# Fillers in the first twenty heads, and casts, gate splits and subtractions spread over heads, in an attention and expert kernel

## The edit

Up to head 19 there are four unread products instead of two. The query casts run one per head in heads 4 to 9, where heads 5 to 7 had two each. The gate split runs in five parts in heads 12 to 16. The subtractions on GpSimd wait for a count of score products besides the casts. Gathers 10 and 14 also wait until the gathers just ahead of them have landed, as gathers 4, 8 and 12 did already.

```diff
+FILLED = 20
...
-            def query_high(g):
+            def query_high(g, c):
...
+                cols_ = slice(g * 512, (g + 1) * 512)
                 dve.wait_ge(k_stored[g], 32)
-                for c in range(2):
-                    cols_ = slice(g * 512, (g + 1) * 512)
-                    dve.wait_ge(mixT_copied, 8 + 2 * g + c + 1)
-                    dve.tensor_copy(parts[:, 0, c, cols_], qT[:, c, cols_]).then_inc(q_high, 1)
+                dve.wait_ge(mixT_copied, 8 + 2 * g + c + 1)
+                dve.tensor_copy(parts[:, 0, c, cols_], qT[:, c, cols_]).then_inc(q_high, 1)
...
-            def split_gates():
+            def split_gates(part):
...
-                if 5 <= i < 8:
-                    query_high(i - 4)
-                if i == 14:
-                    split_gates()
-                if i == 15:
-                    dve.tensor_scalar(tc[:, 0:1], nl[:, 0:1], -0.5, None, ALU.mult)
-                    link(dve.tensor_scalar(tc[:, 4:9], tilen[:, 0:5], float(RING), float(RING), ALU.mult, ALU.add))
+                if 4 <= i < 10:
+                    query_high(1 + (i - 4) // 2, i % 2)
+                if 12 <= i < 17:
+                    split_gates(i - 12)
...
+                    wait(pool, qk_done, paced(j))
...
-            low_parts(kT, k_high, 1, 4, k_low)
-            low_parts(qT, q_high, 1, 4, q_low)
+            low_parts(kT, k_high, 1, 4, k_low, lambda j: j - 2)
+            low_parts(qT, q_high, 1, 4, q_low, lambda j: j + 5)
...
-                if n in (4, 8, 12):
+                if n in (4, 8, 10, 12, 14):
                     pool.wait_ge(gathered[(n - 1) % YG], ((n - 1) // YG + 1) * TOPK * 16)
...
-                spare(2 + i % 2, 2)
+                spare(2 + i % 2, 4 if i < FILLED else 2)
```

More of the change, by code:

```diff
@@ L585, in _ @@
             head_means(0)
-            query_high(0)
+            for c in range(2):
+                query_high(0, c)
             for c in range(2):
@@ L609, in _ @@
             dve.tensor_copy(MHL[64:, P:], r2[0:64, :]).then_inc(rows_done, 1)
-            def split_gates():
[L612 to L616, removed]
-                low = cmp8[0:2, :, :].rearrange("p e j -> p (e j)")
[L618 to L622, removed]
+            def split_gates(part):
+                low = cmp8[0:2, :, :].rearrange("p e j -> p (e j)")
+                if part == 0:
+                    dve.wait_ge(const_loaded, 11 * 16)
+                    link(dve.tensor_copy(wg0H[:, :, :], wg0[:, :, :]))
+                    link(dve.tensor_tensor(wg0L[:, :, :], wg0[:, :, :], f32(wg0H[:, :, :]), ALU.subtract))
+                if part == 1:
+                    link(dve.tensor_copy(wg1H[:, :, :], wg1[:, :, :]))
+                    dve.tensor_tensor(wg1L[:, :, :], wg1[:, :, :], f32(wg1H[:, :, :]), ALU.subtract).then_inc(gate_split, 1)
+                    dve.tensor_scalar(tc[:, 0:1], nl[:, 0:1], -0.5, None, ALU.mult)
+                if part == 2:
+                    link(dve.tensor_copy(zHL[:, :], bcv[0:2, 3, :]))
+                    link(dve.tensor_tensor(low, bcv[0:2, 3, :], f32(zHL[:, :]), ALU.subtract))
+                if part == 3:
+                    link(dve.tensor_scalar(low, low, ident[0:2, 1:2], None, ALU.mult))
+                    dve.scalar_tensor_tensor(zHL[:, :], f32(zHL[:, :]), ident[0:2, 0:1], low, ALU.mult, ALU.add).then_inc(bias_split, 1)
+                    dve.wait_ge(bias_split, 1)
+                if part == 4:
+                    link(dve.tensor_scalar(tc[:, 4:9], tilen[:, 0:5], float(RING), float(RING), ALU.mult, ALU.add))
             def constant(k, shape):
@@ L1639, in _, with low_parts @@
             last.then_inc(gatew_done, 1)
-            def low_parts(src, copied, first, last, signal):
+            def low_parts(src, copied, first, last, signal, paced=lambda j: 0):
                 for j in range(2 * first, 2 * last):
```

## What the kernel has to compute

```python
def _L0_xattn_ref(q, k, v, igate_w, igate_b, fgate_w, fgate_b, norm_w):
    ...
    log_fg_mat = log_f_cum[:, :, :, None] - log_f_cum[:, :, None, :]
    log_D = jnp.where(ltr, log_fg_mat + ig[:, :, None, :], -jnp.inf)
    max_log_D = jnp.max(log_D, axis=-1, keepdims=True)
    D = jnp.exp(log_D - max_log_D)
    qk = jnp.einsum('bhsd,bhtd->bhst', qh, kh) / jnp.sqrt(jnp.float32(dh))
    C = qk * D
    normalizer = jnp.maximum(jnp.abs(jnp.sum(C, axis=-1, keepdims=True)), jnp.exp(-max_log_D))
    h = jnp.einsum('bhst,bhtd->bhsd', C / (normalizer + EPS_BACKEND), vh)
    ...
x = x + _L0_xattn_ref(_layernorm(x, axis=-1), ctx_1024, ctx_1024, ...)
x = x + _L0_ffn_ref(_layernorm(x, axis=-1), ...)
x = x + _L1_xattn_ref(ctx_1024, _layernorm(x, axis=-1), ...)
x = x + _L1_ffn_ref(_layernorm(x, axis=-1), ...)
```

## The kernel as it stood

| | before |
|---|---|
| median of 3 runs | 1859.48 us (1858.26 to 1865.48) |
| profiled execution, its own time / span | 1870.7 us / 1868.4 us |
| mean granted TensorE clock | 0.924 |
| granted clock, 56 to 60 / 60 to 64 us | 1.00 / 0.98 |
| granted clock in every 4 us from 64 to 224 us | 0.50 |
| score products of the 64 heads | 46.9 us to about 213 us |
| busy over the span: TensorE, VectorE, ScalarE, GpSimd | 93%, 65%, 26%, 24% |

### Profiler output for the unedited kernel

One profiled execution on the slowest core, in us unless ns is written; L12 is line 12 of the kernel. 1 busy time (PEld: TensorE's weight loads), 2 busy tenths in 40 slices (PEclk: granted clock), 3 DMA queues, 4 the chain that ended last, 5 costly groups with the idle time before them and its releaser, 6 DMA issues.

```text
span 1868.4 us, 28976 instructions
## 1 busy us (share of the span) xinstructions
PE 1733.6 (93%) x9720; PEld 1487.5 (80%) x9721; DVE 1213.8 (65%) x2477; ACT 477.9 (26%) x844; POOL 452.6 (24%) x297
## 2 busy tenths in 40 slices
PE   6999998778895679899999999999999999999998
PEld 5888766338894468788888888888888888888887
DVE  6433487845665579566676666766667666676665
ACT  4322343213442246421121111111111121111211
POOL 2422115768843641110010100101001010010100
PEclk9655599889997889899999999999999999999999
DMA  6946102228864310001010010000001001000001
GB/s 203 289 155 222 49 9 71 84 80 245 272 200 136 102 57 1 18 18 35 18 34 17 17 34 17 34 17 17 34 17 34 17 17 34 17 34 17 17 0 45
DMA packets 72002, 127.49 MB, mean 68 GB/s; under 512 B 8320, under 2 KB 51776, under 8 KB 71808
## 3 DMA queue, kind: packets, MB, share of 16 engines
q1 hardware_dynamic: 38096, 84.31, 14.0%
q10 hardware_dynamic: 27696, 25.51, 4.3%
q0 software_dynamic: 6144, 16.79, 2.8%
HBM read 82.54 MB, written 44.04 MB: 68 GB/s over the span
## 4 chain that ended last, share of the span: by engine, by line
PE 79%; issue 5%; DVE 4%; POOL 3%; DMA 3%; ACT 2%; POOLq 0%; DVEq 0%; SPq 0%; another core or an unknown queue 0%; ACTq 0%
PE ps L1976 38%; PE ps L1992 19%; PE ps L2083 4%; DMA slots_in<-xn,idS 3%; PE ps L1775 2%; PE ps L2102 2%; POOL slots_in L1704 2%; PE ps L2180 2%; PE ps L2158 1%; PE ps L1844 1%; PE ps L1845 1%; PE ps L2063 1%; PE ps L1827 1%; PE ps L1833 1%; PE ps L1843 1%
## 5 line engine op out<-in xcount | busy, mean ns | idle before, releaser
L1976 PE MATMUL ps<-xTH,wH 128*128 128x512 f32 x1024 | 402.8, 393 | 1.6 <-DVE hF L1226 1.6
L1976 PE MATMUL ps<-xTH,wL 128*128 128x512 f32 x1024 | 402.3, 393 | 0.0
L1976 PE MATMUL ps<-xTL,wH 128*128 128x512 f32 x1024 | 399.1, 390 | 0.0
L1374 ACT ACTIVATE sg<-ps 128x512 f32<-128x512 f32 x264 | 157.5, 597 | 886.2 <-PE ps L1976 873.6
L1226 DVE TENSOR_TENSOR hF<-sg,ps 128x512 f32<-128x512 f32 x256 | 175.8, 687 | 302.9 <-ACT sg L1374 302.9
L1676 POOL TENSOR_TENSOR wL<-wS,wH 128x1536 fp32r<-128x1536 f32 x32 | 111.9, 3497 | 961.1 <-ACT wH L1369 961.1
L1992 PE MATMUL ps<-wL,hH 128*128 128x256 f32 x1024 | 289.8, 283 | 0.0
L1992 PE MATMUL ps<-wH,hL 128*128 128x256 f32 x1024 | 289.7, 283 | 0.0
L1992 PE MATMUL ps<-wH,hH 128*128 128x256 f32 x1024 | 288.6, 282 | 0.5 <-DVE hL L1235 0.5
L1235 DVE TENSOR_TENSOR hL<-hF,hH 128x512 fp32r<-128x512 f32 x256 | 258.4, 1009 | 0.1
L1976 PEld LDWEIGHTS ps<-xTL,wH 128*128 128x128 f32 x1024 | 192.9, 188 | 42.2
(11 more groups left out here) (396 smaller groups left out, 2622.5 us busy)
## 6 DMA issues: line engine op xcount, KB each, us to landing
wS<-in_w SPq DMA_DIRECT2D x32, 768.0 KB
slots_in<-eS SPq DMA_DIRECT2D x16, 768.0 KB, 5.9
eS<-in_wr SPq DMA_DIRECT2D x32, 384.0 KB, 4.2
xl<-slots_in ACTq DMA_DIRECT2D x48, 256.0 KB, 3.9
slots_out<-yo ACTq DMA_DIRECT2D x48, 256.0 KB, 2.8
k_parts<-parts SPq DMA_DIRECT2D x8, 512.0 KB, 6.4
q_parts<-parts SPq DMA_DIRECT2D x8, 512.0 KB, 4.1
stackA<-k_parts SPq DMA_DIRECT2D x24, 128.0 KB, 2.7
```

The source lines that it names most:

```text
L1374: act.activation(sg[:, b, :], ps[:, b, :], ACT.Silu).then_inc(silu_done, 1)
L1976: last = pe.matmul(ps[:, 2 * half + b, :], piece(w, s, slot, col, P), v[:, k, g * 512:(g + 1) * 512], start=q == 0, stop=q == 5)
```

## Expected

TensorE, paced by its granted clock, bounds the heads: 72 us saved, less at most 10 us for products and a few for landings (at most 8), a few back; about 62 us less, 1797 us, range 1784 to 1862 us.

## On the chip

Change in run time: -3.7%.

The changed kernel takes 1790.76 us (median of 4 runs, 1789.22 to 1792.07), the kernel before 1858.87 us beside it (1856.06 to 1865.48). The ratio is 0.9628 with a 95% interval of 0.9602 to 0.9655: 68 us less.

What follows compares the result with a forecast made beforehand.

Steps and rivals of the forecast that it cites:

- The mechanism: Heads: VectorE's lateness idles TensorE 1.31 us before head 10, halving the clock; kept full, 54 heads save 1.33 us each, 72 us.
- removes the trigger in two ways: Early heads: spreading casts one per head over six heads, and two more unread products in heads 0 to 19; 72 us together.
- the second way: Heads 0 to 19: two more unread products each fill TensorE, at a cost of at most 10 us; no separate gain given.
- each store more time to land: Query casts: one per head over six heads gives key-part stores longer and keeps VectorE's turn short; no separate size.
- The added products: Heads 0 to 19: two more products cost at most 0.50 us a head, 10 us over twenty heads.
- The two landings: Gathers: two extra landings bound at 3.9 us each, 8 us at most if nothing hides them; a few expected.
- A few us back from the half-clock work behind the heads: Right behind the heads: work that ran at half clock would give a few us back.
- The feared fall in the middle: Mid-stage heads: VectorE's head sums have far less room at full clock, so the clock may fall; near 1830 us, inside the range.
- The prediction's strongest rival: Early heads: another VectorE delay halves the clock anyway, fillers cost about 14 us, time about 1874 us; slower given 0.20.

Runs made afterwards that it cites:

- the one with 0.94 and 0.99 us: Kernel before with four unread products in heads 0 to 19, plus four unused VectorE statistics operations behind each of heads 6 and 7: 1869.32, 1794.97, 1866.05, 1791.15 us.
- the kernel with gaps of 0.60 and 0.34 us besides: Kernel before with four unread products in heads 0 to 19, plus unused VectorE statistics operations, three behind head 6, one behind head 7: 1790.54 us.

## Review

### Why the prediction was right on the time and wrong on one of its two levers

The prediction said 1797 us, 62 us less, by a clock that stays full through the heads; measured were 1790.8 us, 68 us less.

**The mechanism held.** Before, TensorE idled 0.77 and 1.31 us ahead of heads 9 and 10, because VectorE stood behind the store of key parts (its casts waited 1.09 and 0.79 us for it) and then took long over the casts; the granted clock fell from 1.00 to 0.50, and heads went from 1.47 to 2.80 us. After, the clock is 1.00 to the last head. The last value product starts 67.9 us earlier, and the measured gain is 68 us. The first of the two gaps, in the kernel before:

```profile
60.80 0.39 PE L1827 MATMUL ps<-stackC 96*128 96x256 f32 x1 [0.77 <-DVE Cm L667]
```

The sum from the rows: 54 heads at 1.33 us are 71.8 us, plus the 2.1 us of the two gaps, less 20 x 0.33 = 6.6 us for the products, which makes 67.3 us.

**The step that failed: that the change "removes the trigger in two ways", with one cast per head as the first.** The main cause of the gain is the second way, the pair of added unread products in each of the first twenty heads. With them alone, put into the kernel before, it took 1789.1 us (1788.4 to 1789.3), the whole gain. With the spreading and the landings but without the products it took 1828.7 to 1868.2 us: the first cast still waited 2.13 us for a store and left a gap of 0.95 us, and in the profiled execution head 32 waited 2.44 us for its stack, behind which the clock fell. Nor does one cast per head leave "each store more time to land": of the three stores that the casts wait for, the first is now asked for in head 4 instead of 5, the second in head 6 as before, and only the third later, in head 8 instead of 7. The prediction noticed that longer heads delay VectorE's turn, and set it off against later subtractions; it should have asked which of the two was enough by itself, and which transfer comes next when heads of 1.47 us run on. The spreading leaves no gap of TensorE from head 3 to the last head in the changed kernel (with the products alone, 0.52 and 1.02 us remain), but that bought no time here. So the time came out right although one of the two ways added nothing to it.

**What the products do.** They slow a head from 1.47 to 1.80 us, and stores and stacks have then landed when they are wanted. When gaps of 0.61 and 1.31 us were put back among the products, by useless VectorE work, the clock fell in 3 of 4 executions (1864 to 1873 us, against 1793 us in the one that held); with more such work in one place (one gap of 2.32 us in the profiled execution) it fell in 7 of 10. These counts say that the products mainly act by keeping the gaps short; a pause in their place, which would show it, was not run. Whether they also make a given gap less dangerous is left open: some executions held where the kernel before never did, on small counts.

**Terms that were mis-sized.**
- The added products: bounded at 0.50 us a head, 10 us; they cost 0.33 us, 6.6 us. The 0.50 us was the record's duration of two products, which runs on into the next one; the distance between score products is the price.
- The two landings: bounded at 8 us, with a few expected. With them undone the changed kernel took 1789.6 us (1786.2 to 1794.3), no different. The gathers span 99.4 us with them and 95.5 us without, and that is hidden: the large experts start at 701.5 and 701.3 us.
- A few us back from the half-clock work behind the heads: none. The clock falls there anyway (0.72 from 148 to 152 us, then 0.50), and from the last value product to the first scatter it is 56.7 us after and 57.0 us before.
- The feared fall in the middle, from VectorE's head sums at full pace, did not come: no execution profiled at full clock has an idle gap of TensorE behind VectorE from head 18 to the last head's score products. A fall in the middle, at 1829 and 1831 us, did come without the added products, but behind the load of a stack.

**The other side.** The prediction's strongest rival, a fall in spite of the products at about 1874 us, did not happen in this kernel, but with the same products and VectorE held up by useless work the executions that fell took 1864 to 1877 us.

### What to carry to other kernels

Where the clock is lost behind waits of about a microsecond and does not come back for the rest of the stage, price the wait by what follows it: here 2 us of idling cost 70 us. Delay on TensorE can be a cure: 6.6 us of work that nobody reads let slower partners land in time here, and it has to stand ahead of the wait that it is to cover. When a change has several parts with one purpose, try each by itself before crediting it, and give single execution times where a kernel stands near the edge, since its median jumps between two values.

### What the runs showed of the hardware

- In these traces the fall does not go by the length of a gap alone. Among the added products, one profiled gap of 2.32 us left the clock at 1.00, and two gaps of 0.94 and 0.99 us, or of 0.61 and 1.31 us, were followed by 0.50. The same kernel also differs from one execution to the next: the kernel profiled with 2.32 us kept the clock in 3 executions and lost it in 7, the one with 0.94 and 0.99 us kept it in 2 and lost it in 2; how long the gaps were in the executions that were not profiled is not known. With no profiled gap over 1.02 us among the products none of 8 executions fell (the products alone, and the kernel with gaps of 0.60 and 0.34 us besides). On variation between executions the Trainium skill has, in "TensorE: Matmul & The Clock Gate", Part 1, that how many products run slow at a kernel's start is run-variable; here it is the fall in mid-kernel that varies.
- Once down, the clock did not come back in the heads: in the kernel before TensorE's records show no idle time from 64 to 224 us, and the clock was 0.50 in all of it. It came back in the work behind the heads (0.89 from 228 to 232 us, 0.69 from 232 to 236 us, 1.00 from 236 us), around idle gaps of TensorE of 2.17 and 1.36 us.
- A VectorE cast of 128x512 took 0.42 us by itself (at 56.64 us in the kernel after) and 1.22 us beside a GpSimd subtraction that began 0.34 us earlier and ran 1.28 us. Timeline of the kernel after:

```profile
58.10 1.28 POOL L1652 TENSOR_TENSOR parts<-qT,parts 128x512 fp32r<-128x512 f32 x1 [2.32 <-PE ps L1834]
58.44 1.22 DVE L577 CAST parts<-qT 128x512 fp32r<-128x512 f32 x1
```

The cast ends 0.28 us behind the subtraction. The Trainium skill, "SBUF — State Buffer", section "SBUF: two separate sides", says that a VectorE operation in a two-port mode, or with two SBUF inputs, and a GpSimd operation share a port pair as an exclusive lock, and that the later one blocks for the whole instruction of the other. The trace agrees so far as the cast ends only behind the subtraction, which is not lengthened: 1.22 us is the 0.94 us left of the subtraction and 0.28 us more, less than the 0.42 us of a cast by itself. In which mode the cast ran no run shows. In the kernel before, a pair of casts that began ahead of GpSimd's subtractions took 0.76 us, and pairs beside them took 1.28 and 1.72 us, in the very heads ahead of the gaps.
